# A one-core decoder in one launch: four changes to the order of issue, and causal masking moved to another engine

**Trace summary.** The page is one execution under the profiler, slowest core; times in us unless marked ns, Lnnn a source line. Parts: engine busy times, 40 slices in busy tenths (PEclk is TensorE's granted clock), DMA queues, the critical chain, the costliest instruction groups (busy, mean ns, idle before and its releaser), DMA issues. The chain is left out here.

```text
span 2047.7 us, 31477 instructions
## 1 busy us (share of the span) xinstructions
PE 1712.8 (84%) x10315; PEld 1180.7 (58%) x10316; DVE 1176.8 (57%) x2170; ACT 891.0 (44%) x1648; POOL 564.4 (28%) x395
## 2 busy tenths in 40 slices
PE   5989999999778998789999765999988999823794
PEld 3347777777567997489999642333333333512583
DVE  5557787878553445411111164988877788758313
ACT  2477777776223333534444222266654656410111
POOL 0009999999501110033333203000000000000241
PEclk9889999999989999889999987799998999865697
DMA  2005565556341000557777506202010020020354
GB/s 76 3 11 114 118 120 116 122 113 124 72 161 52 0 0 13 184 157 212 236 217 210 162 9 221 57 2 56 2 46 13 2 57 2 1 83 0 119 164 128
DMA packets 90868, 182.01 MB, mean 89 GB/s; under 512 B 12706, under 2 KB 51964, under 8 KB 85228
## 3 DMA queue, kind: packets, MB, share of 16 engines
q1 hardware_dynamic: 64956, 136.70, 21.0%
q0 software_dynamic: 25792, 43.79, 12.0%
HBM read 120.06 MB, written 31.03 MB: 74 GB/s over the span
## 5 line engine op out<-in xcount | busy, mean ns | idle before, releaser
L1962 DVE TENSOR_REDUCE heads_partial<-heads_round 128x1 f32<-128x401 f32 (+11 forms) x715 | 370.0, 575 | 91.6 <-PE heads_round L1864 40.2
L590 POOL TENSOR_TENSOR mamba_read<-mamba_state,mamba_c_all 128x1024 f32<-128x1024 f32 x128 | 323.9, 2740 | 156.9 <-DVE mamba_state L570 155.1
L1946 ACT ACTIVATE heads_probs<-heads_scores 128x1024 f32<-128x1024 f32 (+4 forms) x296 | 260.3, 918 | 217.6 <-PE heads_scores L1896 108.7
L570 DVE TENSOR_TENSOR_SCAN mamba_state<-mamba_decay,mamba_a_log,mamba_ring 128x512 f32<-128x512 f32 x192 | 230.9, 1261 | 57.9 <-ACT mamba_decay L533 32.9
L1864 PE MATMUL heads_round<-heads_k,heads_q 96*128 96x401 bf16 (+11 forms) x715 | 229.3, 363 | 27.9 <-DVEq L1977 16.3
L533 ACT ACTIVATE mamba_decay<-mamba_dt,mamba_rate 128x512 f32<-128x512 f32 x256 | 184.3, 720 | 104.7 <-DVE mamba_state L570 100.4
L477 PEld LDWEIGHTS mamba_ring<-mamba_diag_b,mamba_x 128*128 128x128 f32 x1536 | 180.0, 192 | 26.3 <-issue 21.7
L1864 PEld LDWEIGHTS heads_round<-heads_k,heads_q 96*128 96x128 bf16 x715 | 63.6, 99 | 216.2 <-DVE heads_partial L1962 154.2
L477 PE MATMUL mamba_ring<-mamba_diag_b,mamba_x 128*128 128x128 f32 x1536 | 181.2, 275 | 2.2 <-issue 2.2
L1893 PE MATMUL heads_scores<-heads_q,heads_k 99*128 99x512 bf16 (+4 forms) x592 | 171.6, 360 | 5.0 <-issue 5.0
L489 PE MATMUL mamba_y_ps<-mamba_read,ident 128*128 128x512 f32 x288 | 137.9, 601 | 32.2 <-POOL mamba_read L590 32.2
(11 more groups left out here) (448 smaller groups left out, 2758.1 us busy)
## 6 DMA issues: line engine op xcount, KB each, us to landing
route_W<-in_L_ffn_W_dram SPq DMA_DIRECT2D x39, 1024.0 KB
mamba_inner<-mamba_read POOLq DMA_DIRECT2D x56, 512.0 KB, 5.4
mamba_c_all<-mamba_spread SPq DMA_DIRECT2D x64, 256.0 KB, 3.2
heads_q<-heads_q SPq DMA_DIRECT2D x20, 384.0 KB, 5.9
heads_k<-heads_k SPq DMA_DIRECT2D x20, 300.2 KB, 9.0
route_b<-in_L_ffn_b_dram SPq DMA_DIRECT2D x39, 128.0 KB, 3.2
choice_W<-in_L_ffn_W1T_dram SPq DMA_DIRECT2D x8, 512.0 KB, 3.7
choice_W<-in_L_ffn_W3T_dram SPq DMA_DIRECT2D x8, 512.0 KB, 4.6
```

The lines of the kernel that those rows point to most:

```text
L570: nc.vector.tensor_tensor_scan(state[p % STATES][:, u % PAIR, :], decay[u % DECAYS][:], ring[:, slot_of_unit[u] % RING, :], carry[:, n, m: ...
L590: nc.gpsimd.tensor_tensor(read[p % READS][:], state[p % STATES][:], c_all[k % 2][:].unsqueeze(1).broadcast_to([P, PAIR, C]), ALU.mult).the ...
L1946: nc.scalar.activation(probs[u % 2][0:m, 2 * p:2 * p + 2, c:512], scores[p][0:m, :, c:512], ACT.Exp, scale=SCALE).then_inc(probs_ready, 1)
L1962: V.reduce_max(partial[:, j * GT + t, c:c + 1], source[:, 0:size], AX_X).then_inc(piece_done, 1)
```

**Starting point.**

| what | value |
| --- | --- |
| time, median of 3 runs | 2046.61 us (2044.84 to 2046.8) |
| the profiled execution: its own time / its span | 2049.41 us / 2047.7 us |
| busy: PE, DVE, ACT, POOL | 1712.8 (84%), 1176.8 (57%), 891.0 (44%), 564.4 us (28%) |
| mean granted TensorE clock | 0.909 |
| first routed block begins, second begins | 816, 875 us |
| second routed block ends, query block begins | 1174, 1232 us |

**Computes.**

```python
# L0 feed-forward: two of eight experts for each token
logits = x @ router_W + router_b
w, idx = jax.lax.top_k(logits, K)
...
h = xhat[:, :, None, :] * ln_g + ln_b
a = jax.nn.gelu(jnp.einsum('bseh,ehf->bsef', h, W1) + b1, approximate=False)
y = jnp.einsum('bsef,efh->bseh', a, W2) + b2
y = y + x[:, :, None, :]
out = jnp.einsum('bseh,bse->bsh', y, gates)
# L1 cross-attention: 16 heads of 16 channels, causal
scores = jnp.einsum('bhqd,bhkd->bhqk', qh, kh) / np.sqrt(D_HEAD).astype(jnp.float32)
if CAUSAL:
    mask = jnp.triu(jnp.ones((T, Tk), dtype=bool), k=1)
    scores = jnp.where(mask[None, None], -jnp.inf, scores)
attn = jax.nn.softmax(scores, axis=-1)
out = jnp.einsum('bhqk,bhkd->bhqd', attn, vh)
out = out.transpose(0, 2, 1, 3).reshape(B, T, D_MODEL)
return jnp.einsum('btd,ed->bte', out, w_o)
```

**Patch.** In the first routed block the two slots' first weights are loaded after the 9th and the 13th value store, not ahead of all. The row statistics move from the normalisation's block to the end of the second routed block; the weights of the self-attention are loaded in a block ahead of the routed part. The query block stores only the first four of eight query units; the other four, the values and the output weights are issued in the main block. The mask matmuls go; GpSimd sets the probabilities of later keys to zero after the exponential, and the mix waits for it.

```diff
@@ route_to_two, first block, SyncE
-                    sp.wait_ge(expert_ready, 1)
-                    for h in range(2):
-                        load_W1(sp, h, h)
-                        load_b2(sp, h, h)
                     for n in range(KT):
                         sp.wait_ge(kv_kept, UNITS + n + 1)
                         sp.dma_start(v_dram[0:ksize[n], n, :], value_ring[n % V_BUFS][0:ksize[n], :]).then_inc(value_stored[n % V_BUFS], 16)
+                        if n in (FIRST_W, KT - 1):        # FIRST_W = KT - 5
+                            h = int(n == KT - 1)
+                            sp.wait_ge(expert_ready, 1)
+                            load_W1(sp, h, h)
+                            load_b2(sp, h, h)
@@ route_to_two, second block, VectorE, after the last slot
+                    for g in range(GROUPS):
+                        dve.wait_ge(rows_back[g], 16)
+                        for t in range(g * GT, (g + 1) * GT):
+                            tile_stats(nc, constants, X, t).then_inc(stats_left, 1)
+                    dve.wait_ge(stats_left, TILES)
@@ attend_heads
+        def store_queries(sp, n):
+            o, c = n // len(parts) * P, n % len(parts) * 512
+            for at, part, many in QUERY_RUNS:
+                sp.dma_start(q_dram[o:o + P, at:at + many, c:c + 512],
+                             parts[n % len(parts)][:, part:part + many, :]).then_inc(parts_stored[n % len(parts)], 16)
@@ attend_heads, query block, SyncE
-                    for n, (o, c) in enumerate(units):
+                    for n in range(B):
                         sp.wait_ge(part3, n + 1)
-                        for at, part, many in QUERY_RUNS:
-                            sp.dma_start(q_dram[o * P:(o + 1) * P, at:at + many, c:c + 512],
-                                         parts[n % B][:, part:part + many, :]).then_inc(parts_stored[n % B], 16)
-                        if n == B - 1:
-                            for h in range(B):
-                                sp.wait_ge(parts_stored[h], len(QUERY_RUNS) * 16)
-                            load_queries(sp, 0, 0)
-                    sp.dma_start(w_o[:], w_oT).then_inc(w_o_loaded, 16)
-                    sp.dma_start(values[:, 0:KT - 1, :], v_dram[:, 0:KT - 1, :]).then_inc(values_loaded, 16)
-                    sp.dma_start(values[0:ksize[-1], KT - 1, :], v_dram[0:ksize[-1], KT - 1, :]).then_inc(values_loaded, 16)
+                        store_queries(sp, n)
+                    for h in range(B):
+                        sp.wait_ge(parts_stored[h], len(QUERY_RUNS) * 16)
+                    load_queries(sp, 0, 0)
@@ attend_heads, main block, SyncE, first
+                    sp.dma_start(values[:, 0:KT - 1, :], v_dram[:, 0:KT - 1, :]).then_inc(values_loaded, 16)
+                    sp.dma_start(values[0:ksize[-1], KT - 1, :], v_dram[0:ksize[-1], KT - 1, :]).then_inc(values_loaded, 16)
+                    for n in range(len(parts), 2 * len(parts)):
+                        store_queries(sp, n)
+                    sp.dma_start(w_o[:], w_oT).then_inc(w_o_loaded, 16)
@@ attend_heads, main block, GpSimd
-                    with pool.Fori(0, QUADS // 2) as i:
-                        for h in range(2):
-                            pool.wait_ge(values_free, i * 2 + (h + 1))
-                            copy_values(i * 2 + h, h)
+                    copy_values(0, 0)
+                    for quad in range(QUADS):
+                        if quad + 1 < QUADS:
+                            pool.wait_ge(values_free, quad + 2)
+                            copy_values(quad + 1, (quad + 1) % 2)
+                        for u in diagonal:
+                            g, k = units[u]
+                            c = (k - g * GT) * P
+                            m = ksize[k]
+                            pool.wait_ge(probs_ready, quad * (2 * U) + (2 * u + 2 + 2))
+                            block_of = probs[u % 2][0:m, :, c:c + P]
+                            nc.gpsimd.affine_select(out=block_of, in_=block_of, compare_op=ALU.is_ge, fill=0.0, base=0,
+                                                    pattern=[[0, QUAD], [1, P]], channel_multiplier=-1).then_inc(later_cleared, 1)
@@ attend_heads, main block, TensorE
                                         last = nc.tensor.matmul(scores[p][0:m, e, c:512], keys[h][j][:, k * P:k * P + m],
-                                                                queries[h][j][:, g * GS + c:(g + 1) * GS], start=True, stop=not diag)
-                                        if diag:
-                                            last = nc.tensor.matmul(scores[p][0:m, e, c:c + P], ident_b[:, 0:m], laterT[:],
-                                                                    start=False, stop=True)
+                                                                queries[h][j][:, g * GS + c:(g + 1) * GS], start=True, stop=True)
...
                                     pe.wait_ge(probs_ready, quad * (2 * U) + (2 * u + 2 + 2))
+                                    if u in diagonal:
+                                        pe.wait_ge(later_cleared, quad * len(diagonal) + (diagonal.index(u) + 1))
@@ program
+        one = loads_ahead(nc, keep, "one", weights("L1_attn", "wv", "woT", "bv", "bo"))
         with ExitStack() as route_keep:
...
-        with ExitStack() as one_keep:
-            one = loads_ahead(nc, one_keep, "one", weights("L1_attn", "wv", "woT", "bv", "bo"))
-            normalise(nc, "route_norm", X, xT, constants, arrived=slots_back)
+        if True:
+            normalise(nc, "route_norm", X, xT, constants)
```

More of the change, by code:

```diff
@@ L990, in route_to_two @@
             V_BUFS = 4
+            FIRST_W = KT - 5
             value_ring = [sb(f"value_ring{h}", [P, D]) for h in range(V_BUFS)]
@@ L1289, in route_to_two @@
             key_rest = sb("key_rest", [P, 512])
-            cuts = sem("cuts")
+            cuts, stats_left = sem("cuts"), sem("stats_left")
             parts_stored = [sem(f"parts_stored{h}") for h in range(CUTS)]
@@ L1591, in attend_heads @@
         later = keep("later", [P, P], BF16)
-        laterT = keep("laterT", [P, P], BF16)
         w_o_loaded = outer.enter_context(nc.semaphore("heads_w_o_loaded"))
@@ L1655, in _ @@
                     nc.gpsimd.memset(later[:], 0.0).then_inc(zeroed, 1)
-                    nc.gpsimd.memset(laterT[:], 0.0).then_inc(zeroed, 1)
-                    pool.wait_ge(zeroed, 3)
+                    pool.wait_ge(zeroed, 2)
                     nc.gpsimd.affine_select(out=ident_b[:], in_=ident_b[:], compare_op=ALU.not_equal, fill=1.0, base=0,
@@ L1661, in _ @@
                                             pattern=[[-1, P]], channel_multiplier=1).then_inc(masks_made, 1)
-                    nc.gpsimd.affine_select(out=laterT[:], in_=laterT[:], compare_op=ALU.is_ge, fill=BIG, base=0,
-                                            pattern=[[1, P]], channel_multiplier=-1).then_inc(masks_made, 1)
-                    pool.wait_ge(masks_made, 3)
+                    pool.wait_ge(masks_made, 2)
                     for h in range(2):
@@ L1741, in attend_heads @@
             U = len(units)
+            diagonal = [u for u, (g, k) in enumerate(units) if k >= g * GT]
+            later_cleared = sem("later_cleared")
             def pieces_of(t):
@@ L1842, in _ @@
                     pool.sem_inc(values_free, 2)
-                    with pool.Fori(0, QUADS // 2) as i:
-                        for h in range(2):
-                            pool.wait_ge(values_free, i * 2 + (h + 1))
-                            copy_values(i * 2 + h, h)
+                    copy_values(0, 0)
[11 more added lines that the diff above has]
+                                                    pattern=[[0, QUAD], [1, P]], channel_multiplier=-1).then_inc(later_cleared, 1)
                     pool.wait_ge(values_ready, 2 * QUADS)
+                    pool.wait_ge(later_cleared, QUADS * len(diagonal))
                 @block.tensor
@@ L1869, in piece @@
                         last.then_inc(piece_ready, 1)
-                    pe.wait_ge(masks_made, 3)
+                    pe.wait_ge(masks_made, 2)
                     pe.wait_ge(ones_made, 2 * QUAD + 4)
@@ L1884, in _ @@
                                     c = max(0, (k - g * GT) * P)
-                                    diag = k >= g * GT
                                     m = ksize[k]
```

**Forecast.** TensorE and VectorE together were taken to bound the long attention stage, DMA and block ends the short stages ahead. Gains of 6 + 1.5 + 6 + 3.5 = 17 us gave 2030 us, range 2017 to 2041.

**After the run.** Run time went down by 1.1%.

The kernel after takes 2024.17 us in the median of four runs (2018.95 to 2029.76), beside 2046.7 us for the kernel before on the same chip (2044.84 to 2049.77). The ratio is 0.9889, with a 95% interval of 0.9851 to 0.9927. The profiled execution took 2029.76 us and its span is 2028.0 us, 19.7 less than the span of before. The four runs of after differ in their granted clock: 0.913 and 0.914 in the two near 2029.5 us, of which the profiled one is the longer, 0.920 and 0.921 in the two near 2019 us.

A forecast was written before the change was run, and what follows sets the result against it.

The forecast's parts named there:

- the value stores: First routed block: stores ahead of weights end the token-place search about 8 us earlier, less about 2 us; 6 us gained.
- the statistics: Behind the second routed block: run as rows arrive, ending about 4 us sooner, less about 2.5 us; 1.5 us gained.
- the query stores: Query block's end: without the tail the main block waits only for queries to land, about 1261.7 us; 6 us gained.
- the masks: Main attention block: 208 mask matmuls, 11 us, leave TensorE; GpSimd's 52 clears cost 10 us at worst; 3.5 us gained.
- The other side: First routed block: weights then share the DMA engines with the row gathers, which takes back about 2 us.
- the 4 us: Behind the second routed block: statistics run as the rows arrive end about 4 us sooner.
- The block of loads: Weight loads moved out of the statistics' way reappear in an earlier block and cost about 2.5 us there.
- The strongest way to slower: Main block: clears take 1.6 us, each mix waits 1 us, 52 us against 11 gained, near 2074 us; slower 0.06.

**Why the prediction held for the sum, and where its steps missed.**

The forecast was 2030 us, as the sum of four gains: 6 us by the value stores, 1.5 by the statistics, 6 by the query stores and 3.5 by the masks. The kernel takes 2024.17 us. By the traces two terms were too small, one was too large, and one had the wrong sign; that the sum came out near is in part luck.

**The main cause is the order of the value stores, with the masks close behind.** With only the value stores issued ahead of the weights, the kernel took 2038.52 us beside 2048.04, by the medians the largest single part of the 22.5 us; with only the masks changed it took 2040.41, and the intervals of the two (ratios of 0.9924 to 0.9964 and 0.9931 to 0.9968) don't tell them apart. In the traces the stage with the stores gives 9.3 of the 19.7 us between the spans; it varies, and beside four other kernels with the old order and four buffers it would give 6.1 to 8.3. In the kernel before, the copy into the ring of four value buffers waited 11.79 us for a store that was queued behind two 1 MB weight loads; TensorE stood behind that copy, and the search for token places behind TensorE. With the stores first the wait is 1.74 us. That it is the wait for a buffer, and not the number or the order of bytes ahead of the search, was shown by a ring of 13 buffers in the old order of issue: its stores still landed late (4.8 us in the median), no buffer was waited for, and the second routed block came 59.00 us behind the normalisation of the context instead of 70.37.

The trace of the kernel before has one of these stores landing 7.1 us after its issue, with a median of 1.9. The Trainium skill, "DMA: Bandwidth & Descriptors", section "Queues, rings and completion order", says that "on each SDMA engine descriptors are consumed in ring order"; by that rule a small store waits for the large loads queued ahead of it in the same rings. The trace agrees: SyncE issued the two weight loads, each with a small load of biases, ahead of these stores, and the next ones behind them took 6.7 to 7.1 us where most took 1.9.

The step that sized this term was off on both sides. The search was said to end 8 us sooner and ended 13.2 sooner (10 to 12 sooner than in the four other kernels). The wait for a buffer alone shrank by 10.05 us. Besides the wait itself, TensorE paid for having stood still: it was idle for 9.20 us, its granted clock fell to 0.50 in 855 to 860 us, and the matmuls behind the pause ran at 0.54, so that a group of 16 took 1.25 us instead of 0.75. In the kernel after the clock is 1.00 in both windows up to 860 us. The other side, the weights that now share the DMA engines with the row gathers, was put at 2 us and took 4.0 (2.9 with the value stores alone): a gather landed in 6.2 us (5.7) instead of 2.9. The stage was 9.3 us shorter, 10.4 with this part alone, instead of 6.

**The query stores** were said to bring 6 us: without the last stores and value loads at its end the query block would end early, and the main block would wait only for its queries, until 5.9 us after they were asked for. The mechanism was right, the main block starts 4.2 us sooner (5.0 with this part alone). The landing was mis-sized: the last query load was issued by 1249.24 us and the first piece ran at 1257.12, 7.9 us later. The values and the other stores, which moved into the same time, travel alongside; that they cause the 2 us was not tested. Over whole runs this part alone gave 6.1 us (2041.33 beside 2047.47). That twelve more stores might hold up the first row maxima did not happen: their first store still leaves 9.77 us after the block's start; with this part alone it lands in 3.2 us instead of 1.4, and by the second row maxima nothing of that is left.

**The masks** were said to bring 3.5 us: 11 us of mask matmuls, less up to 10 us in which the mix waits for GpSimd's clears. The main block is 4.2 us shorter, 2.8 with this part alone, so the net was near and both of its parts were not. Without any mask and any clear the main block is only 5.9 us shorter, for TensorE's busy time falls by 7.3 us in place of 11, and its idle time rises by 1.8: its matmuls wait for VectorE's row maxima as long as before (11.1 us in all instead of 10.7 in the largest group of these waits). The granted clock in the block was 0.93 instead of 0.94; how much of the missing 11 us went there was not tested. And a clear takes 0.635 us, not 0.8; 48 of 52 are hidden behind scores and pieces, and only the last unit of each quad, which has none behind it, waits: TensorE's weight loads for it by 2.9 us in all, its matmuls by 1.2. By the traces of the kernels with and without clears these cost 3.1 us in the main block; over whole runs the two differ by 0.5 us, and the runs don't tell them apart. Beyond that the masks' part brought about 4 us that the forecast had no term for, in code behind the main block that is not changed: it takes 277.1 us instead of 281.8, and does so in just the kernels without mask matmuls; nearly all of it lies in its first 45 us, where TensorE has a granted clock of 0.90 instead of 0.77 and a small load lands in 1.7 us instead of 3.5. So this part alone gave 7.6 us (2040.41 beside 2048.04).

**The statistics** were said to bring 1.5 us, as they would end 4 us sooner for 2.5 us in a block of loads elsewhere. The step that failed is the 4 us: they are 1.2 us sooner (15.01 us from the last scatter to the normalisation instead of 16.16). They can't start before the rows arrive, 4.0 us after these were asked for, they take 5.81 us instead of 5.32, and a block end of 1.06 us still follows. The block of loads costs 2.15 us, near the forecast. In the traces this part makes the kernel about 1 us slower; alone it took 2044.97 us beside 2047.47, no difference that can be measured (ratio 0.9979 to 1.001).

The terms as the traces of the kernel after show them are then 9.3 us for the value stores, 4.2 for the query stores, 4.2 for the main block and 4.7 behind it, less 0.9 for the statistics (2.14 - 1.28) and 1.8 in the other code that no part touches: 19.7 us. The forecast was near the time because its misses pulled both ways: the stores' stage was put up to 3.3 us too low and the code behind the main block at nothing, the statistics 2.4 and the query stores 1.8 us too high. The strongest way to slower, clears of 1.6 us that hold up every mix, did not come: a clear takes 0.635 us.

**What to carry to other kernels.**

A ring of buffers whose stores go out by a queue is only as deep as that queue is free: put large loads that nobody needs yet behind the small stores that free a buffer, and ask which engine stands behind the buffer. A wait that stops TensorE is worth more than its own length, since the matmuls behind it ran at a granted clock of 0.54 here; and what is moved out of its way will meet some other transfer, here the gathers. When work is moved to an engine that has time, look for the places where nothing runs between its result and its use, such as the last unit of a loop, and count only what the other engines let you keep.

**What the runs showed that was not expected.**

The code behind the main attention block is the same in all kernels, yet it takes about 4 us less in the three without mask matmuls (277.1, 277.6 and 277.75 us) than in the other five (280.5 to 281.8). Two rows of the timeline of before, and the same of after, show where a part of it goes:

```profile
1800.35 0.29 DVE L2199 COPY choice_wg_rep<-choice_wg 128x256 f32<-128x256 f32 x1 [5.31 <-DMA choice_wg<-in_L_ffn_WgT_dram]
...
1800.70 10.09 PE L2153 MATMUL choice_score_ps<-xT,choice_wg_rep 128*128 128x512 f32 x16 [6.39 <-DVE choice_wg_rep L2199]
```

```profile
1781.29 1.00 DVE L2217 COPY choice_wg_rep<-choice_wg 128x256 f32<-128x256 f32 x1 [2.70 <-DMA choice_wg<-in_L_ffn_WgT_dram]
...
1782.34 8.83 PE L2171 MATMUL choice_score_ps<-xT,choice_wg_rep 128*128 128x512 f32 x16 [4.49 <-DVE choice_wg_rep L2217]
```

The weights by which the last feed-forward chooses are waited for 2.70 us instead of 5.31, but their copy takes 1.00 instead of 0.29 us; from the issue of their load to the first of the 16 score matmuls it is 2.74 us instead of 3.86. These matmuls take 8.83 instead of 10.09 us. With the masks' part alone they take 9.07, with neither masks nor clears 8.90, but in the kernels with mask matmuls between 8.53 us (the statistics moved alone) and 10.15, so this part does not go with the masks. It goes with the granted clock: 0.83 at 8.53 us, 0.81 at 8.83, 0.70 at 10.09 and 10.15.

The windows from the first add behind the main block to the end of these matmuls hold all of the difference; from there to the end it is 236.9 us before and 236.8 after (columns as above):

```profile
1765.94:1810.79 44.85, 33.70 (x136) 24.47 (x134) 22.59 (x63) 11.41 (x24) 3.18 (x8) 0.77 0.29 94
```

```profile
1750.93:1791.17 40.24, 31.00 (x136) 22.78 (x134) 23.18 (x63) 11.43 (x24) 3.19 (x8) 0.90 0.27 88
```

TensorE does the same 136 matmuls in 2.7 us less at the higher granted clock, and stands idle 1.9 us less, 1.1 of it by the sooner load. In the other two kernels without mask matmuls the clock of this stretch is 0.85, in the other four with them 0.81 to 0.82.

The DMA view of before, from the issue of that load to its landing (1796.84 to 1800.35 us), has a packet on q8, one of the two queues that carry instructions, and the same view of after (1779.60 to 1781.29 us) has none:

```profile
q8 instruction: 1, 0.02, 2.4%
...
choice_wg<-in_L_ffn_WgT_dram SPq DMA_DIRECT2D x1, 8.0 KB, 3.5
```

```profile
choice_wg<-in_L_ffn_WgT_dram SPq DMA_DIRECT2D x1, 8.0 KB, 1.7
```

All five kernels with mask matmuls have such a packet on q8 there and land the load in 3.0 to 3.5 us; the three without have none on q8 there and land it in 1.6 to 1.7. A shorter program whose code is fetched at other moments would explain that; no run moved the fetch alone, so it stays a likely cause that is not shown. Why the granted clock stands higher there was not tested and stays open.
